# The turning of the experts' shares and the second biases, moved from ahead of the expert tiles to behind the first chunk scores

### What does this kernel compute?

```python
hpre = jnp.einsum('th,ehf->tef', x, W1) + b1
act = jax.nn.silu(hpre)
y = jnp.einsum('tef,efh->teh', act, W2) + b2
out = jnp.einsum('te,teh->th', cw, y)          # cw: two experts' shares per row, the rest 0
shared = jax.nn.silu(x @ Ws1 + bs1) @ Ws2 + bs2
out = out + SHARED_SCALE * shared              # g = silu(out); x = x + s * g
```

### What was edited?

On TensorE, the turning of the shares and the second biases go from between the dense products behind the first chunk scores. On ScalarE, the copies to `cwT` and `gate` go behind the tiles, ahead of the load of the table for Exp. The copy of the first biases has a semaphore of its own, `bias_taken`, and `routing_in_psum` counts it third.

```diff
@@ sync @@
         e.wait_ge(m["y_scattered"], 16 * SLOT_TILES)
-        e.wait_ge(z["shares_taken"], 2 * NB + 1)
+        e.wait_ge(z["shares_taken"], 2 * NB)
@@ scalar @@
         for g in range(1, GROUPS):
             activate(g)
-        for s in seqs:
-            e.wait_ge(z["routing_in_psum"], 2 + s + 1)
-            e.activation(m["cwT"][:, s * T:(s + 1) * T], m["bank"][0:E, HT + s, :], ACT.Copy).then_inc(z["shares_taken"], 1)
-        e.wait_ge(z["routing_in_psum"], 5)
-        e.activation(m["bias_at"]..., ACT.Copy).then_inc(z["shares_taken"], 1)
+        e.wait_ge(z["routing_in_psum"], 3)
+        e.activation(m["bias_at"]..., ACT.Copy).then_inc(z["bias_taken"], 1)
...
-        for s in seqs:
-            e.wait_ge(z["shared_done"], GROUPS + (s + 1) * GROUPS // NB)
-            e.activation(m["gate"][:, s * T:(s + 1) * T], m["bank"][:, s, :], ACT.Copy).then_inc(z["shares_taken"], 1)
-        e.wait_ge(z["shares_taken"], NB + 1)
+        e.wait_ge(z["bias_taken"], 1)
         for j in STEPS:
...
+        for s in seqs:
+            e.wait_ge(z["routing_in_psum"], 3 + s + 1)
+            e.activation(m["cwT"][:, s * T:(s + 1) * T], m["bank"][0:E, HT + s, :], ACT.Copy).then_inc(z["shares_taken"], 1)
+        for s in seqs:
+            e.wait_ge(z["shared_done"], GROUPS + (s + 1) * GROUPS // NB)
+            e.activation(m["gate"][:, s * T:(s + 1) * T], m["bank"][:, s, :], ACT.Copy).then_inc(z["shares_taken"], 1)
         load_table(e, m, ACT.Exp)
@@ tensor @@
         shared(2)
-        e.wait_ge(z["routing_ready"], SHARES)
+        shared(3)
         e.wait_ge(z["b_loaded"], 32)
-        for s in seqs:
-            turn_shares(s)
-        shared(3)
         e.wait_ge(z["routing_ready"], OWNERS)
         for f in range(NF):
             ins = e.matmul(m["bank"][:, UP + 1, ...], m["b1"][0:E, f * P:(f + 1) * P], m["owner"][0:E], ...)
         ins.then_inc(z["routing_in_psum"], 1)
-        e.wait_ge(z["shares_taken"], NB)
-        for g in range(GROUPS):
-            shared_biases(g)
         wait_taken(e, "kT", NB - 1)
-        e.wait_ge(z["shares_taken"], NB + 1)
+        e.wait_ge(z["bias_taken"], 1)
         e.wait_ge(z["experts_loaded"], 32)
...
         chunk_scores(e, m, 0)
-        e.wait_ge(z["shares_taken"], 2 * NB + 1)
+        e.wait_ge(z["routing_ready"], SHARES)
+        for s in seqs:
+            turn_shares(s)
+        e.wait_ge(z["shares_taken"], NB)
+        for g in range(GROUPS):
+            shared_biases(g)
+        e.wait_ge(z["shares_taken"], 2 * NB)
         e.wait_ge(z["kbd_ready"], 2)
         chunk_scores(e, m, 1)
```

More of the change, by code:

```diff
@@ L233 @@
     "act_ready", "shared_done", "xt_done", "xt_ready", "expert_up_done", "hr_ready", "ht_done", "ht_ready", "y_done", "y_ready",
-    "kbd_ready", "tails_zeroed", "steps_done", "steps_in_psum", "steps_ready", "shares_taken", "experts_loaded", "ones_ready",
+    "kbd_ready", "tails_zeroed", "steps_done", "steps_in_psum", "steps_ready", "shares_taken", "bias_taken", "experts_loaded", "ones_ready",
     "normed", "routing_ready", "routing_in_psum", "keys_ready")
@@ L587, in _ @@
             activate(g)
-        for s in seqs:
-            e.wait_ge(z["routing_in_psum"], 2 + s + 1)
-            e.activation(m["cwT"][:, s * T:(s + 1) * T], m["bank"][0:E, HT + s, :], ACT.Copy).then_inc(z["shares_taken"], 1)
-        e.wait_ge(z["routing_in_psum"], 5)
-        e.activation(m["bias_at"].rearrange("p f j -> p (f j)"), m["bank"][:, UP + 1, 0:NF * SLOT_TILES], ACT.Copy).then_inc(z["shares_taken"], 1)
+        e.wait_ge(z["routing_in_psum"], 3)
+        e.activation(m["bias_at"].rearrange("p f j -> p (f j)"), m["bank"][:, UP + 1, 0:NF * SLOT_TILES], ACT.Copy).then_inc(z["bias_taken"], 1)
         e.wait_ge(z["hidden_done"], GROUPS)
```

### What does the profiler show before the change?

How to read it: one execution, slowest core, us unless ns; L and a number is a source line. 1 busy time by engine, 2 the same in 40 slices (tenths; PEclk the granted TensorE clock), 3 DMA queues, 4 the chain that set the end, 5 groups by cost and what they waited for, 6 DMA issues and landing times.

```text
span 590.3 us, 11880 instructions; the slowest of 8 cores (572.4 to 590.3 us)
## 1 busy us (share of the span) xinstructions
PE 515.8 (87%) x4473; PEld 377.7 (64%) x4473; DVE 432.8 (73%) x827; ACT 335.5 (57%) x819; POOL 238.3 (40%) x164
## 2 busy tenths in 40 slices
PE   8986899997897648899999989898899999988892
PEld 7874665553664536566777666787675767665692
DVE  3699999941968829978888866456978888867332
ACT  2642577774434516357787666545567678756512
POOL 4074034435737265445555411145535555501111
PEclk9896699998968957789999999999989999999997
DMA  7853920001620000000000002000100000000001
GB/s 164 214 201 68 234 107 19 29 23 45 183 105 10 2 0 9 20 19 20 20 20 20 19 1 81 2 1 10 32 7 19 20 19 20 20 2 2 1 1 36
DMA packets 19818, 26.93 MB, mean 46 GB/s; under 512 B 3985, under 2 KB 14618, under 8 KB 19474
## 3 DMA queue, kind: packets, MB, share of 16 engines
q1 hardware_dynamic: 18514, 23.59, 15.4%
q0 software_dynamic: 1248, 2.57, 1.3%
HBM read 18.02 MB, written 4.63 MB: 38 GB/s over the span
## 4 chain that ended last, share of the span: by engine, by line
PE 38%; DVE 10%; ACT 8%; issue 5%; POOL 3%; ACTq 0%; DVEq 0%; POOLq 0%
PE bank L1424 6%; PE bank L1240 5%; ACT early L1623 4%; PE bank L865 4%; PE bank L1913 3%; PE bank L1410 2%; PE bank L1427 2%; PE bank L1923 2%; PE bank L1530 2%; DVE nmax L1772 2%; PE bank L1507 2%; PE bank L1488 2%; PE bank L1258 2%; PE bank L1462 2%; PE bank L857 2%
## 5 line engine op out<-in xcount | busy, mean ns | idle before, releaser
L1623 ACT ACTIVATE early<-bank,nmax 128x512 f32<-128x512 f32 (+3 forms) x128 | 66.1, 525 | 81.0 <-PE bank L1240 43.8
L890 POOL TENSOR_TENSOR work<-work,sint 128x512 f32<-128x512 f32 x28 | 37.2, 1347 | 90.2 <-ACT work L875 88.0
L1772 DVE TENSOR_REDUCE nmax<-bank 128x2 f32<-128x1024 f32 (+1 forms) x64 | 51.2, 821 | 25.0 <-PE bank L1427 24.5
L126 POOL TENSOR_TENSOR nrm<-nrm,minus_half 128x16 f32<-128x16 f32 x16 | 58.8, 3675 | 4.8 <-DVE nrm L899 3.5
L646 POOL DMA_INDIRECT y_rows<-xs x23 | 26.4, 1149 | 64.6 <-ACT xs L558 64.6
L1723 POOL TENSOR_TENSOR early<-v,rsum 128x512 f32<-128x512 f32 x16 | 27.2, 1700 | 54.0 <-DVE rsum L1779 54.0
L1240 PE MATMUL bank<-early 128*64 128x512 f32 (+3 forms) x256 | 41.5, 445 | 0.2 <-DVE kL L119 0.2
L727 PEld LDWEIGHTS bank<-w,turned 128*128 128x128 f32 x184 | 22.3, 191 | 23.5 <-issue 23.5
L1424 PE MATMUL bank<-qH,kH 64*128 64x512 f32 (+3 forms) x128 | 27.3, 423 | 10.5 <-ACT early L1623 8.1
L727 PE MATMUL bank<-w,turned 128*128 x184 | 26.0, 284 | 6.3 <-ACT turned L551 6.1
L711 PE MATMUL bank<-w,xt 128*128 x46 | 27.8, 687 | 1.9 <-ACT xt L538 1.6
(11 more groups left out here) (312 smaller groups left out, 1533.7 us busy)
## 6 DMA issues: line engine op xcount, KB each, us to landing
w<-in_w SPq DMA_DIRECT2D x2, 2048.0 KB
v2s<-v SPq DMA_DIRECT2D x30, 130.0 KB, 2.3
x_slots<-in_slots SPq DMA_DIRECT2D x1, 1495.0 KB, 14.0
xs<-x_slots SPq DMA_DIRECT2D x2, 520.0 KB, 8.9
early<-late SPq DMA_DIRECT2D x8, 128.0 KB, 4.7
yg<-y_rows SPq DMA_DIRECT2D x4, 256.0 KB, 5.3
wqkv_raw<-in_wqkv SPq DMA_DIRECT2D x1, 768.0 KB, 5.2
turned<-in_wqkv SPq DMA_DIRECT2D x1, 768.0 KB, 4.5
```

What stands on the lines that cost most here:

```text
L126: return e.tensor_tensor(a, a, exponent, ALU.pow)
L890: return e.tensor_tensor(o[:, :, :, a:a + half], r[:, :, :, half - a:2 * half - a], m["sint"][:, l, :, t % NT, a:a + half].unsqueeze(2).br ...
L1623: ins = e.activation(m["p1"][:, h, KOFF[k]:KOFF[k] + KLEN[k]], m["bank"][:, FS + h, AT[k]:AT[k] + KLEN[k]], ACT.Exp, bias=m["nmax"][:, p % ...
L1772: ins = e.tensor_reduce(m["nmax"][:, p % 2, k, :], m["bank"][:, FS:FS + 2, AT[k]:AT[k] + KLEN[k]], AX.X, ALU.max, negate=True)
```

### What were the times without the change?

| what | value |
|---|---|
| median of 3 runs | 590.95 us |
| the profiled execution's own time | 592.1 us |
| its span, slowest core (of 572.4 to 590.3) | 590.3 us |
| busy: PE, DVE, ACT, POOL | 515.8, 432.8, 335.5, 238.3 us |
| granted TensorE clock, slowest core | 0.918 |

### What did the forecast say?

The prediction took TensorE and ScalarE in series ahead of the tiles, and the moved work on the path behind them, as the bound: 9.6 us added less 3.4 won gives +6.2, so 597.2 us, range 593.3 to 601.5.

### Did it help?

The kernel now needs 1.9% more time.

The kernel after takes 602.69 us, the median of 4 runs (597.87 to 604.05), against 591.18 us before (589.0 to 594.29). The ratio is 1.0193, with a 95% interval of 1.0117 to 1.0269. The change makes the kernel slower by about 11.5 us. On the chip of the experiments, executions in which one die took over 1% longer than the other at a lower granted clock are left out of the times, so that only two times count for two of the kernels there, and the profile of the kernel without the moved work is of such an execution (586.28 us).

A forecast was written before the change was run, and what follows sets the result against it.

The forecast's parts named there:

- That is 9.6 us: Between first and second chunk scores: turning 4.5 us, share copy wait 0.6, biases 3.9, last gate copy wait add up unhidden.
- The first tile starts about 3.4 us earlier: Ahead of the tiles: last dense product and key copies start about 2.4 us earlier, and the gate copies' 1.05 us goes.
- ScalarE's chain: Ahead of the tiles: bias copy, 16 key copies (4.8 us), two gate copies (1.05 us), then the first tile's copy.
- Its users have several microseconds of slack: Behind the tiles: the gathering of the experts' rows starts later, but its users can wait several microseconds.
- The way to 589 us: Faster case: the turning's whole stretch won ahead of the tiles, work behind them about 7 us; faster by over 0.5%: chance 0.05.

### Why was the prediction wrong?

The forecast was slower by 6.2 us, 597.2 us in all with a range up to 601.5; measured were 602.69 us, slower by 11.5. The direction and the mechanism were right: 9.6 us more behind the expert tiles, 3.4 us less ahead of them. Both sizes were off, to the same side.

- **The main cause** is the work now between the first and the second chunk scores. Nothing hides it: the second scores and the chunk steps stand behind it on TensorE itself, and VectorE had long finished the scan (it stood idle for 20.4 us ahead of the scores on the slowest core before). From the first scores to ScalarE's copies of the steps the mean core took 5.7 us before and 16.8 us after. With the turning, the share copies and the second biases left out altogether, everything else as changed, the stretch took 5.4 us and the kernel 588.14 us, 0.9938 of before (0.9886 to 0.9991).
- **"That is 9.6 us", the sum of the work behind the tiles, failed as too small**: the mean stretch grew by 11.1 us. The turning was quicker than taken (3.66 us against 4.5) and the waits for the two pairs of copies were about as said (0.68 and 0.69 against 0.6 each). On the slowest core the biases took 5.2 us against 3.9, and the second scores with the chunk steps 5.25 us, where a full clock gives 3.81; the latter had no term at all. Both have one reason. The sum took the biases at a higher clock than their row in the old place (5.0 us on the slowest core before), while the granted clock fell in the new place too. With matmuls of as many columns that use all 128 rows and columns of the array, the clock stayed at 1.00 on 7 of 8 cores and the stretch took 14.4 us on them, instead of 17.0.
- **"The first tile starts about 3.4 us earlier" failed as too large**: it is 2.3 us in the mean (61.7 to 59.4), part of which is chance, since from the end of the dense activations to the first tile the mean is only 1.1 us shorter (12.6 to 11.5). Two things ate it. On cores 0 to 3 the last dense product now follows an idle TensorE at half the clock (3.8 us, where it took 2.05), and on two of them the first biases too (1.90 us, where they took 1.07). On cores 4 to 7 the next wait showed: there the first tile waits 7.8 to 8.7 us for the load of the sorted rows, and one of these cores began its first tile at 56.77 us both before and after. The forecast checked only ScalarE's chain there.
- **The rest.** These two terms as measured give +8.8 us instead of +6.2. The mean core's span grew by about 10 us (581.7 us before, 591.9 us over the four executions after), the reported time by 11.5. The difference of 1 to 3 us is not assigned to a stage. In the profiled execution it lay in the chunk attention behind the steps' copies, which took 77.3 us before and 82.0 us after on the slowest core, but 76.2 and 77.0 us in the mean. Other executions do not bear this out as an effect of the change: the slowest core stood 8.6 us above the mean core before, and 4.7 to 11.7 us, in the mean 8.2, in the four executions after.
- **"Its users have several microseconds of slack", of the gathering of the experts' rows, was misread.** Before, GpSimd's first use of these rows waited 0.4 to 1.7 us for them on all cores. It cost nothing, because the loads and the scores moved together (on the slowest core the loads stood 4.5 us ahead of the steps' copies before and 5.2 after): after, that use waited at most 0.3 us.

What stays open is why attention takes over 79 us on some cores. Of the 24 core profiles of kernels that keep the thin matmuls behind the tiles (the change twice, and that with only the biases there) 10 did, of the 24 of the others (before, the moved work left out, the full array) 3. It goes with a lower mean granted clock in that stage (0.69 to 0.73 on these 13 cores, 0.72 to 0.83 on the other 35), but filling the array did not rid it of such cores, and no run here controls that course. The way to 589 us that the forecast named did not come about: it supposed that all 8.6 us of the turning's time on TensorE, from 49.99, would be won, but for 5.8 of them TensorE would have waited for ScalarE's last activations anyway.

The Trainium skill's page "TensorE: Matmul & The Clock Gate", Part 1, says that the clock has two levels, 1.2 and 2.4 GHz, and that the hardware sets it by how busy TensorE has been recently. The two levels agree with this case: every stretch of the six profiles was granted 0.5 or 1.0. Busyness alone does not explain it: at 91% busy with the full array the clock was 1.00, and at 92% busy with thin matmuls 0.80.

### What carries over to other kernels?

Before small work is moved off a start, look at what ends the wait there once it is gone (here a load behind a scatter), and whether its new place has another engine's work to hide behind; work between two stages in series costs its full length. Price moved matmuls at the clock that they will find and leave behind, the matmuls after them too. With eight cores and the slowest counted, a stage that is long on the slowest core of one profile proves little: compare the mean core and the slowest one over several executions before calling it an effect.

### What did the runs show of the hardware that was not expected?

Matmuls with 1 or 8 rows, or 8 columns of weights, did not keep the clock although TensorE was 92% busy: in the change it fell on all 8 cores, 6.2 to 8.4 us after the start of the turning, on 6 of them within the biases (pairs of 0.38 us became 0.63) and on 2 just behind them. With 128 rows and columns in the same count it did not fall there on any. A matmul over the full array took hardly longer at the same clock: 0.39 us a pair against 0.38, and 3.84 us for the 32 turning matmuls against 3.66.
